# Attention stage of a twelve-stage kernel: scores computed again with keys on partitions, exponentials used as the stationary operand of the values product

## The chip, the cores and the metric

The kernel runs on one core of a Trainium2 chip. The metric is the device time of one execution in microseconds (us), as the median of several runs. Inside a core, TensorE (PE in the rows) multiplies matrices into PSUM, VectorE (DVE), ScalarE (ACT) and GpSimd (POOL) work elementwise, and each engine runs its own instruction stream in order and waits on semaphores for the others.

## The reference

The program is four "macaron" layers, each `x + 0.5*ffn(ln(x))`, `x + mixer(ln(x))`, `x + 0.5*ffn(ln(x))`, over x of shape (2, 512, 256) in float32. The change touches one of the twelve stages, the mixer of the second layer:

```
importance = (x @ Wi + bi)[..., 0]                 # one number per token
mask = importance > threshold, or among the top 32 # 0 or 1 per token
q = (x @ Wq + bq).reshape(B, S, 16, 16)
k = (x @ Wk + bk).reshape(B, S, 16, 16) * mask
v = (x @ Wv + bv).reshape(B, S, 16, 16) * mask
scores = einsum("bqhd,bkhd->bhqk", q, k) * 0.25
attn = softmax(scores, axis=-1)
out = einsum("bhqk,bkhd->bqhd", attn, v).reshape(B, S, H) @ Wo + bo
```

A masked token is not left out of the softmax: its score is 0 and its value 0. So it adds exp(0 - max) to the denominator and nothing to the numerator.

## The kernel before, in words

The stages run one after the other; at the start of each, `enter` makes every engine wait until all four have ended the stage before. A stage's last work is the layer norm of its result and the transposed copy `hT` that the next stage multiplies. In the attention stage the 1024 tokens are 8 query tiles of 128. Its first part (importance, ranking, q for all tokens, a gather of the selected tokens by one-hot products, k and v of at most 128 selected tokens for each half) fills `qT`, `kT` and `vv`. Heads have 16 features and are padded to 32 rows, four heads (r = 0..3) to 128 partitions and four such groups (m = 0..3). Then comes the part that is changed, the loop over the query tiles:

- `scores` (PE): 16 products of 32 rows, queries on the output's partitions, keys along the free axis, into four PSUM banks. DVE takes the maximum over keys of each head (`red`, one for each bank), clamps it and scales it by -0.25 (`ts`). ACT computes exp with that bias for each head by itself (16 activations of 128x128), summing into `dn`, and a small exp of the maxima for the 384 tokens that are not among the 128 keys.
- `scale` (DVE): denominators, a reciprocal, and the four 128x512 blocks of exponentials multiplied by it.
- `PT` (PE, ACT): 16 transposes, and four 128x512 copies out of PSUM, so that keys are on partitions.
- `av` (PE, ACT): 16 products with the 128x32 values as the stationary operand and 128 columns of `PT` moving, each into 32 partitions; one 128x512 copy to `oT`.
- `wo` (PE, DVE): four accumulated products with padded `Wo`, added to X. After it come the norm steps `na` (statistics on DVE, square root on ACT), `nb` (reciprocal and scaling on DVE) and `turn` (two transposes, and a copy to `hT`, by ACT for even tiles and DVE for odd ones).

`attn_order` writes out the order in which every engine meets these steps: each turn t of its outer loop takes one step of tile t - age for every age in a written list, which is the same list for all engines. PSUM has 8 banks, given out in turn by `ps.take`: a new use of a bank waits until the use eight before it was read (`frees`). Engine calls go through the helper lines L78 (`mm`), L82 (`tr`), L86 (`act`), L90 (`tt`), L94 (`ts`), L98 (`stt`), L102 (`red`), L106 (`rcp`), L110 (`copy`), L114 and L118 (norm statistics), so rows of the trace carry those lines. A float32 product is two rows (two passes) in the trace, a transpose one. Buffers are parts of a few large tensors, so a row names `work`, `wt`, `ering` or `ps`.

An earlier stage, `ret` (retention), has a product that will be spoken of: `o`, line L1288, with 128x128 scores stationary and the 17 columns of `va` (16 values and a column of ones) moving.

Of the kernel before, what the change touches and what calls it, by code (L numbers as in the profile page):

```python
# [6 lines left out]
ALU = mybir.AluOpType  # L7
# [192 lines left out]
def build(nc, D, out):  # L200
    ctx = ExitStack()
    with ctx:
# [101 lines left out]
        def ssd_weights(key, di, nh, wg):  # L304
# [15 lines left out]
                                         ("attn_wo", (4, 256), 0), ("attn_bq", (4,), 0), ("attn_bk", (4,), 0),  # L320
# [221 lines left out]
        def attn_order(si):  # L542
            todo, live, begun = [], [], set()

            def tile(t):
                for step in ("scores", "scale", "PT", "av", "wo"):
                    todo.append((step, t))
                    yield
                yield from after(todo, si, t, begun)

            for t in range(NT + 8):
                for age in (2, 0, 1, 3, 4, 5, 6, 7, 8, 9):
# [1057 lines left out]
        M4.vv = [carve("wt", (16, 32)) for _ in range(2)]  # L1610
        M4.vtmp = W(256)
        flat = [ering[:, j, i * 512:(i + 1) * 512] for j in range(5) for i in range(2)]
        M4.P = [carve("wt", (4, 128)) for _ in range(10)] + [a.rearrange("p (m n) -> p m n", m=4) for a in flat[:2]]
        M4.PT = [a.rearrange("p (m n) -> p m n", m=4) for a in flat[2:]]
        top["wt"] = keep_top
        M4.mx, M4.dn, M4.rc = ([W(16) for _ in range(4)] for _ in range(3))
        M4.oT = [W(4, 128) for _ in range(2)]
        s_lm = sig("before_in")

        def pe_attn(pe, si):  # L1620
# [38 lines left out]
            for s in order[si]:  # L1659
# [13 lines left out]
                elif s[0] == "PT":  # L1673
                    for r in range(4):
                        b = ps.take(pe, "PT", t, r)
                        pe.wait_ge(V, "P", t, r)
                        for m in range(4):
                            pe.tr(b[:, cols(m)], m_.P[(4 * t + r) % 12][:, m, :], ident)
                        pe.then_inc(PE, "PT", t, r)
                elif s[0] == "av":  # L1680
                    b = ps.take(pe, "av", t)
                    pe.wait_ge(V, "v", t // 4)
                    pe.wait_ge(A, "PT", t, 3)
                    for m in range(4):
                        for r in range(4):
                            pe.mm(b[32 * r:32 * r + 32, cols(m)], m_.vv[t // 4][:, 4 * m + r, :], m_.PT[(4 * t + r) % 8][:, m, :],
                                  True, True)
                    pe.then_inc(PE, "av", t)
                elif s[0] == "wo":
                    b = ps.take(pe, "wo", t)  # L1690
                    pe.wait_ge(A, "oT4", t)
                    for m in range(4):
                        pe.mm(b[:, 0:256], m_.oT[t % 2][:, m, :], wts["attn_wo"][:, m, :], m == 0, m == 3)
                    pe.then_inc(PE, "wo", t)

        def a_attn(a, si):
# [10 lines left out]
            for s in order[si]:  # L1707
                a_step(a, s)
                t = s[-1]
                if s[0] == "scores":  # L1710
                    mx, dn, rc = m_.mx[t % 4], m_.dn[t % 4], m_.rc[t % 4]
                    for r in range(4):
                        b, p = ps.of("score4", t, r), m_.P[(4 * t + r) % 12]
                        a.wait_ge(V, "mx", t, r)
                        if t >= 3:
                            a.wait_ge(PE, "PT", t - 3, r)
                        if t >= 4:
                            a.wait_ge(V, "rc", t - 4)
                        for m in range(4):
                            h = 4 * r + m  # L1720
                            a.act(p[:, m, :], b.ap[:, cols(m)], ACT.Exp, scale=0.25, bias=mx[:, h:h + 1],
                                  accum_out=dn[:, h:h + 1]).then_inc(A)
                        a.frees(b)
                    if t >= 4:
                        a.wait_ge(V, "P", t - 4, 3)
                    a.act(rc, mx, ACT.Exp).then_inc(A, "sums", t)
                elif s[0] == "PT":
# [1271 lines left out]
```

## Time and profile before

| | us |
|---|---|
| median of 3 runs | 2217.32 |
| lowest, highest | 2212.41, 2221.61 |
| the profiled execution | 2221.4 |
| its span, first to last instruction | 2219.6 |
| its mean granted TensorE clock, as a share of 2.4 GHz | 0.891 |

The page gives each engine's busy time and share of the span: PE 1803.6 (81%), DVE 1402.1 (63%), ACT 1231.9 (56%), POOL 978.2 (44%). These are means over twelve stages with different limits, so the loop is read from stretches of the timeline. The attention stage's tile loop lies at about 917 to 1008 us of the span, some 4% of it.

### The profile page before, as it was taken

Reading aid. Unit: us, or ns where it says so; the run is one execution under the profiler, and the core shown is the slowest. Engines: PE = TensorE matmul, PEld = TensorE weight load, DVE = VectorE, ACT = ScalarE, POOL = GpSimd, SP = SyncE. Lnnn points to the kernel's source line nnn. Section 1 sums busy time; section 2 is a strip of 40 time slices with the busy share of each in tenths; the row PEclk is TensorE's granted clock in tenths of the full one; section 3 lists DMA queues with packets and bytes.
Section 4 is the critical chain, followed back from the end, with each engine's and each line's share of the span. In section 5 each row is a group of like instructions: output and inputs, shape, how many; then the busy total and the mean of one; then the engine's idle time right before and its main releaser. Section 6 shows DMA issues by size and latency. Waiting matters only on the chain. (4 is left out here: it accounts for less than half of the span.)

```text
span 2219.6 us, 29685 instructions
## 1 busy us (share of the span) xinstructions
PE 1803.6 (81%) x10834; PEld 1472.0 (66%) x10834; DVE 1402.1 (63%) x3044; ACT 1231.9 (56%) x2439; POOL 978.2 (44%) x903
## 2 busy tenths in 40 slices
PE   3599757798479935578978999879999989898799
PEld 2388636677368823456856878757777767676688
DVE  4455545443455557667757766667787777776666
ACT  2167534445137721493286244487888788878543
POOL 2656642100556664003036121026777777779410
PEclk9889967789689966798989999899999999999799
DMA  9567521130257732000000201000000000000010
GB/s 339 204 209 252 176 70 29 27 133 1 87 169 255 243 102 67 1 1 1 1 0 1 85 24 35 1 19 15 20 25 19 25 20 24 20 10 13 35 47 31
DMA packets 95966, 157.45 MB, mean 71 GB/s; under 512 B 11716, under 2 KB 75332, under 8 KB 94660
## 3 DMA queue, kind: packets, MB, share of 16 engines
q1 hardware_dynamic: 86596, 130.27, 18.1%
q0 software_dynamic: 9216, 25.18, 3.6%
q8 instruction: 90, 1.47, 0.3%
q14 instruction: 64, 0.52, 0.1%
HBM read 112.42 MB, written 42.99 MB: 70 GB/s over the span
## 5 line engine op out<-in xcount | busy, mean ns | idle before, releaser
L78 PE MATMUL ps<-work_r 128*128 128x256 f32 (+2 forms) x1392 | 294.9, 304 | 24.4 <-POOL ering_r L90 18.1
L78 PE MATMUL ps<-H_r,wt_r 128*128 128x512 f32 (+1 forms) x732 | 290.6, 437 | 10.8 <-DVE wt_r L90 7.8
L90 DVE TENSOR_TENSOR work<-work,ps 128x512 f32<-128x512 f32 (+4 forms) x314 | 177.7, 566 | 154.7 <-ACT work L86 79.4
L86 ACT ACTIVATE work<-ps 128x512 f32<-128x512 f32 (+3 forms) x355 | 169.1, 497 | 167.9 <-PE ps L78 143.8
L78 PE MATMUL ps<-wt,work 128*128 128x256 f32 (+2 forms) x1144 | 242.4, 390 | 21.1 <-ACT work L86 13.7
L78 PEld LDWEIGHTS ps<-work_r 128*128 128x128 f32 (+1 forms) x1392 | 224.0, 190 | 45.2 <-DVE work L90 14.3
L90 POOL TENSOR_TENSOR ering_r<-ering,work_r 128x512 fp32r<-128x512 f32 (+1 forms) x120 | 183.2, 1532 | 126.4 <-ACT work_r L86 126.1
L78 PEld LDWEIGHTS ps<-wt,work 128*128 128x128 f32 (+1 forms) x1144 | 181.7, 214 | 49.4 <-ACT work L86 17.0
L78 PE MATMUL ps<-ering,work 128*64 128x128 f32 (+3 forms) x1728 | 191.5, 301 | 7.7 <-DVE ering L90 3.1
L98 DVE SCALAR_TENSOR_TENSOR wt<-ps,wt 128x511 f32<-128x511 f32 (+2 forms) x234 | 174.5, 748 | 36.2 <-ACT wt L86 30.5
L78 PE MATMUL ps<-ering_r,work_r 128*128 128x256 f32 (+1 forms) x806 | 193.4, 306 | 1.0 <-ACT work L86 1.0
L78 PEld LDWEIGHTS ps<-ering,work 128*64 128x64 f32 (+1 forms) x1728 | 150.1, 157 | 62.5 <-issue 27.7
L90 POOL TENSOR_TENSOR work<-work 128x256 f32<-128x256 f32 (+2 forms) x164 | 139.6, 853 | 117.2 <-ACT work L86 88.2
L86 ACT ACT_TABLE_LOAD x115 | 147.5, 1283 | 73.2 <-DVE ering L90 40.5
L78 PEld LDWEIGHTS ps<-H_r,wt_r 128*128 128x128 f32 (+1 forms) x732 | 141.2, 193 | 62.2 <-issue 19.2
L78 PE MATMUL ps<-hT_r,wt_r 128*128 128x512 f32 (+1 forms) x432 | 174.3, 403 | 0.0
L78 PE MATMUL ps<-wt,hT 128*128 128x8 f32 (+4 forms) x384 | 112.1, 438 | 58.4 <-DVE hT L110 16.8
L144 POOL DMA_INDIRECT xe<-H,ering x96 | 92.7, 965 | 116.7 <-DVE ering L110 52.9
L86 ACT ACTIVATE work_r<-work 48x256 fp32r<-48x256 f32 (+1 forms) x200 | 99.1, 495 | 78.8 <-DVE work L90 72.1
L90 DVE TENSOR_TENSOR ering<-ering 128x128 f32<-128x128 f32 (+2 forms) x162 | 135.0, 833 | 11.5 <-ACT ering L86 8.0
L86 ACT ACTIVATE lrs<-lmv,epsc 128x1 f32<-128x1 f32 x96 | 28.3, 295 | 200.5 <-DVE lmv L118 162.2
L144 POOL DMA_INDIRECT ering<-ye,get x96 | 93.3, 972 | 103.5 <-DVE X L98 72.3
(210 smaller groups left out, 4326.7 us busy)
## 6 DMA issues: line engine op xcount, KB each, us to landing
ering<-in_moe_w SPq DMA_DIRECT2D x85, 624.0 KB, 4.3
work<-xe SPq DMA_DIRECT2D x64, 256.0 KB, 4.3
ye<-work SPq DMA_DIRECT2D x64, 256.0 KB, 2.3
xe<-early SPq DMA_DIRECT2D x2, 4096.0 KB, 23.9
wt<-in_ssd_wg SPq DMA_DIRECT2D x64, 128.0 KB, 2.2
ye<-early SPq DMA_DIRECT2D x1, 4096.0 KB, 31.9
wt<-in_ssd_wg SPq DMA_DIRECT2D x8, 512.0 KB, 3.6
wt<-in_ret_fc SPq DMA_DIRECT2D x2, 1024.0 KB, 17.3
```

The costliest lines, as they stand in the source:

```text
L78: self.last = self.e.matmul(o, l, r, start=start, stop=stop, skip_group_check=True)
L86: self.last = self.e.activation(o, a, f, **kw)
L90: self.last = self.e.tensor_tensor(o, a, b, op)
L98: self.last = self.e.scalar_tensor_tensor(out=o, in0=a, scalar=s, in1=b, op0=op0, op1=op1, **kw)
L144: self.last = self.e.indirect_dma_start(out=out, out_offset=at(out_off), in_=in_, in_offset=at(in_off))
```

## The change

Of each tile, the maxima are taken as before, but nothing is exponentiated in that layout. The negated maxima are written at columns 16 to 19 of each of four groups of 32, PE transposes that tile once (`max`), and DVE adds it to `qT` (`qt`): the padded rows 16 to 19 of each 32 then hold the negated maxima. The padded rows of `kT` hold a one in the row of their own group m, and zeros. A second set of 16 products (`keys`), now with keys on the output's partitions, so gives scores minus the maximum. ACT exponentiates them in four 128x512 activations straight into `PT`. `av` has each head's 128x128 exponentials as the stationary operand and 17 columns of `vv` moving (16 values, a column of ones), so its output has queries on partitions and the sum of exponentials as 17th column. DVE divides there (`o4`, 128x256), PE turns the result in two transposes (`oT`), ACT copies it (128x256), and `wo` has two products in place of four. The steps and the list of ages are new.

```diff
@@ -543,13 +543,13 @@
             todo, live, begun = [], [], set()
 
             def tile(t):
-                for step in ("scores", "scale", "PT", "av", "wo"):
+                for step in ("scores", "max", "keys", "av", "oT", "wo"):
                     todo.append((step, t))
                     yield
                 yield from after(todo, si, t, begun)
 
             for t in range(NT + 8):
-                for age in (2, 0, 1, 3, 4, 5, 6, 7, 8, 9):
+                for age in (1, 0, 3, 1, 3, 2, 4, 5, 6, 7, 8, 9):
                     if age == 0 and t < NT:
                         live.append(tile(t))
                     if 0 <= t - age < NT:
@@ -1607,14 +1607,15 @@
...
-        M4.vv = [carve("wt", (16, 32)) for _ in range(2)]
+        M4.vv = [carve("wt", (16, 17)) for _ in range(2)]
         M4.vtmp = W(256)
-        flat = [ering[:, j, i * 512:(i + 1) * 512] for j in range(5) for i in range(2)]
-        M4.P = [carve("wt", (4, 128)) for _ in range(10)] + [a.rearrange("p (m n) -> p m n", m=4) for a in flat[:2]]
-        M4.PT = [a.rearrange("p (m n) -> p m n", m=4) for a in flat[2:]]
+        M4.qt = [carve("wt", (4, 128)) for _ in range(2)]
+        M4.mx = [carve("wt", (4, 32)) for _ in range(2)]
+        M4.o2 = [carve("wt", (256,)) for _ in range(2)]
         top["wt"] = keep_top
-        M4.mx, M4.dn, M4.rc = ([W(16) for _ in range(4)] for _ in range(3))
-        M4.oT = [W(4, 128) for _ in range(2)]
+        M4.PT = [ering[:, j, i * 512:(i + 1) * 512].rearrange("p (m n) -> p m n", m=4) for j in range(4) for i in range(2)]
+        M4.dn, M4.rc = ([W(16) for _ in range(4)] for _ in range(2))
+        M4.oT = [W(2, 128) for _ in range(2)]
         s_lm = sig("before_in")
 
...
                             pe.mm(ps.of("score4", t, r).ap[:, cols(m)], m_.qT[rows, m, cols(t)], m_.kT[rows, m, t // 4, :],
                                   True, True)
                     pe.then_inc(PE, "score4", t)
-                elif s[0] == "PT":
+                elif s[0] == "max":
+                    b = ps.take(pe, "max", t)
+                    pe.wait_ge(V, "mx", t)
+                    pe.tr(b[:, 0:128], m_.mx[t % 2].rearrange("p r c -> p (r c)"), ident)
+                    pe.then_inc(PE, "max", t)
+                elif s[0] == "keys":
                     for r in range(4):
-                        b = ps.take(pe, "PT", t, r)
-                        pe.wait_ge(V, "P", t, r)
-                        for m in range(4):
-                            pe.tr(b[:, cols(m)], m_.P[(4 * t + r) % 12][:, m, :], ident)
-                        pe.then_inc(PE, "PT", t, r)
+                        ps.take(pe, "keys", t, r)
+                    pe.wait_ge(V, "qt", t)
+                    for m in range(4):
+                        for r in range(4):
+                            rows = slice(32 * r, 32 * r + 32)
+                            pe.mm(ps.of("keys", t, r).ap[:, cols(m)], m_.kT[rows, m, t // 4, :], m_.qt[t % 2][rows, m, :],
+                                  True, True)
+                    pe.then_inc(PE, "keys", t)
                 elif s[0] == "av":
                     b = ps.take(pe, "av", t)
+                    pe.wait_ge(G, "ones column")
                     pe.wait_ge(V, "v", t // 4)
-                    pe.wait_ge(A, "PT", t, 3)
-                    for m in range(4):
-                        for r in range(4):
-                            pe.mm(b[32 * r:32 * r + 32, cols(m)], m_.vv[t // 4][:, 4 * m + r, :], m_.PT[(4 * t + r) % 8][:, m, :],
+                    for r in range(4):
+                        pe.wait_ge(A, "PT", t, r)
+                        for m in range(4):
+                            h = 4 * m + r
+                            pe.mm(b[:, h * 17:h * 17 + 17], m_.PT[(4 * t + r) % 8][:, m, :], m_.vv[t // 4][:, h, :],
                                   True, True)
                     pe.then_inc(PE, "av", t)
+                elif s[0] == "oT":
+                    b = ps.take(pe, "oT4", t)
+                    pe.wait_ge(V, "o4", t)
+                    for c in range(2):
+                        pe.tr(b[:, cols(c)], m_.o2[t % 2][:, cols(c)], ident)
+                    pe.then_inc(PE, "oT4", t)
                 elif s[0] == "wo":
                     b = ps.take(pe, "wo", t)
                     pe.wait_ge(A, "oT4", t)
-                    for m in range(4):
-                        pe.mm(b[:, 0:256], m_.oT[t % 2][:, m, :], wts["attn_wo"][:, m, :], m == 0, m == 3)
+                    for c in range(2):
+                        pe.mm(b[:, 0:256], m_.oT[t % 2][:, c, :], wts["attn_wo"][:, c, :], c == 0, c == 1)
                     pe.then_inc(PE, "wo", t)
...
                 t = s[-1]
-                if s[0] == "scores":
-                    mx, dn, rc = m_.mx[t % 4], m_.dn[t % 4], m_.rc[t % 4]
+                if s[0] == "keys":
+                    a.wait_ge(V, "mx", t)
+                    if t >= 4:
+                        a.wait_ge(V, "dn", t - 4)
+                    a.act(m_.rc[t % 4].rearrange("p (r m) -> p r m", r=4), m_.mx[t % 2][:, :, 16:20], ACT.Exp, scale=0.25)
+                    a.then_inc(A, "rest", t)
                     for r in range(4):
-                        b, p = ps.of("score4", t, r), m_.P[(4 * t + r) % 12]
-                        a.wait_ge(V, "mx", t, r)
-                        if t >= 3:
-                            a.wait_ge(PE, "PT", t - 3, r)
-                        if t >= 4:
-                            a.wait_ge(V, "rc", t - 4)
-                        for m in range(4):
-                            h = 4 * r + m
-                            a.act(p[:, m, :], b.ap[:, cols(m)], ACT.Exp, scale=0.25, bias=mx[:, h:h + 1],
-                                  accum_out=dn[:, h:h + 1]).then_inc(A)
-                        a.frees(b)
-                    if t >= 4:
-                        a.wait_ge(V, "P", t - 4, 3)
-                    a.act(rc, mx, ACT.Exp).then_inc(A, "sums", t)
-                elif s[0] == "PT":
-                    for r in range(4):
-                        b = ps.of("PT", t, r)
-                        a.wait_ge(PE, "PT", t, r)
+                        b = ps.of("keys", t, r)
+                        a.wait_ge(PE, "keys", t)
                         if t >= 2:
                             a.wait_ge(PE, "av", t - 2)
-                        a.act(m_.PT[(4 * t + r) % 8], b.ap.rearrange("p (m n) -> p m n", m=4), ACT.Copy)
+                        a.act(m_.PT[(4 * t + r) % 8], b.ap.rearrange("p (m n) -> p m n", m=4), ACT.Exp, scale=0.25)
                         a.then_inc(A, "PT", t, r).frees(b)
-                elif s[0] == "av":
-                    b = ps.of("av", t)
-                    a.wait_ge(PE, "av", t)
+                elif s[0] == "oT":
+                    b = ps.of("oT4", t)
+                    a.wait_ge(PE, "oT4", t)
                     if t >= 2:
                         a.wait_ge(PE, "wo", t - 2)
-                    a.act(m_.oT[t % 2], b.ap.rearrange("p (m n) -> p m n", m=4), ACT.Copy).then_inc(A, "oT4", t).frees(b)
+                    a.act(m_.oT[t % 2], b.ap[:, 0:256].rearrange("p (c n) -> p c n", c=2), ACT.Copy)
+                    a.then_inc(A, "oT4", t).frees(b)
...
-                v.ts(m_.vbc[:, h, :], iota, m_.nb[:, h:h + 1], ALU.is_lt).then_inc(V)
+                v.ts(m_.vbc[:, h, :], iota, m_.nb[:, h:h + 1], ALU.is_lt, wts["attn_bk"][:, 4:5], ALU.max).then_inc(V)
...
-            v.wait_ge(G, "kv0")
+            for mx in m_.mx:
+                v.memset(mx, 0.0).then_inc(V)
...
                 if s[0] == "scores":
-                    mx = m_.mx[t % 4]
-                    if t >= 4:
-                        v.wait_ge(A, "sums", t - 4)
+                    mx = m_.mx[t % 2][:, :, 16:20]
+                    if t >= 2:
+                        v.wait_ge(A, "rest", t - 2)
+                        v.wait_ge(PE, "max", t - 2)
+                    v.wait_ge(V)
                     for r in range(4):
                         b = ps.of("score4", t, r)
                         v.wait_ge(PE, "score4", t)
-                        v.red(mx[:, 4 * r:4 * r + 4], b.ap.rearrange("p (m n) -> p m n", m=4), ALU.max).then_inc(V)
-                        v.wait_ge(V)
-                        v.ts(mx[:, 4 * r:4 * r + 4], mx[:, 4 * r:4 * r + 4], 0.0, ALU.max, -0.25, ALU.mult)
-                        v.then_inc(V, "mx", t, r)
-                elif s[0] == "scale":
+                        v.red(mx[:, r, :], b.ap.rearrange("p (m n) -> p m n", m=4), ALU.max).then_inc(V).frees(b)
+                    v.wait_ge(V)
+                    v.ts(mx, mx, 0.0, ALU.max, -1.0, ALU.mult).then_inc(V, "mx", t)
+                elif s[0] == "max":
+                    b = ps.of("max", t)
+                    v.wait_ge(PE, "max", t)
+                    if t >= 2:
+                        v.wait_ge(PE, "keys", t - 2)
+                    v.wait_ge(A, "q", t // 4, 3)
+                    v.tt(m_.qt[t % 2], m_.qT[:, :, cols(t)], bc(b.ap[:, 0:128].unsqueeze(1), [128, 4, 128]), ALU.add)
+                    v.then_inc(V, "qt", t).frees(b)
+                elif s[0] == "av":
+                    b, o2 = ps.of("av", t), m_.o2[t % 2]
+                    po = b.ap[:, 0:272].rearrange("p (h d) -> p h d", d=17)
                     dn, rc = m_.dn[t % 4], m_.rc[t % 4]
-                    v.wait_ge(A, "sums", t)
-                    v.stt(dn, rc, 384.0, dn, ALU.mult, ALU.add).then_inc(V)
+                    v.wait_ge(PE, "av", t)
+                    v.wait_ge(A, "rest", t)
+                    v.stt(dn.rearrange("p (m r) -> p m r", r=4), rc.rearrange("p (r m) -> p m r", r=4), 384.0,
+                          po[:, :, 16].rearrange("p (m r) -> p m r", r=4), ALU.mult, ALU.add).then_inc(V, "dn", t)
                     v.wait_ge(V)
-                    v.rcp(rc, dn).then_inc(V, "rc", t)
+                    v.rcp(dn, dn).then_inc(V)
                     v.wait_ge(V)
-                    for r in range(4):
-                        p = m_.P[(4 * t + r) % 12]
-                        v.tt(p, p, bc(rc[:, 4 * r:4 * r + 4].unsqueeze(2), [128, 4, 128]), ALU.mult).then_inc(V, "P", t, r)
+                    if t >= 2:
+                        v.wait_ge(PE, "oT4", t - 2)
+                    v.tt(o2.rearrange("p (h d) -> p h d", d=16), po[:, :, 0:16], bc(dn.unsqueeze(2), [128, 16, 16]), ALU.mult)
+                    v.then_inc(V, "o4", t).frees(b)
...
-                g.memset(a, 0.0).then_inc(G, "kv0")
+                g.memset(a[:, :, 16:17], 1.0).then_inc(G, "ones column")
...
+    place = np.arange(128)[:, None] % 32
+    spare = np.concatenate([place == 16 + np.arange(4), place >= 16], 1).astype(np.float32)
+    bk = np.concatenate([cols(pad_heads(I["L1_attn_bk"][None])[0]), np.zeros((128, 1), np.float32)], 1)
+    o["attn_bq"], o["attn_bk"] = cols(pad_heads(I["L1_attn_bq"][None])[0]), np.where(place < 16, bk, spare)
+    o["attn_wv"], o["attn_wo"] = rows(I["L1_attn_Wv"]), rows(I["L1_attn_Wo"])
```

What an engine meets in a row, with helper names as above. First PE, one turn in the middle of the loop. In the kernel before the L82 row is 16 transposes (`PT`), the next row `scores`, then `av` (outputs of 32 partitions) and `wo`:

```order
L82 MATMUL ps<-cst,wt 128x128 x16
L78 MATMUL ps<-wt,work 128x128 x16
L78 MATMUL ps<-ering,wt 32x128 x16
L78 MATMUL ps<-wt,work 128x256 x4
L82 MATMUL ps<-cst,wt 128x128 x16
L78 MATMUL ps<-wt,work 128x128 x16
```

The same place of the changed kernel, where the rows are the turn of the maxima, `scores` of the next tile, `oT`, `keys` (`ps<-wt`), `wo` and `av` (`128x17`):

```order
L82 MATMUL ps<-cst,wt 128x128
L78 MATMUL ps<-wt,work 128x128 x16
L82 MATMUL ps<-cst,wt 128x128 x2
L78 MATMUL ps<-wt 128x128 x16
L78 MATMUL ps<-wt,work 128x256 x2
L78 MATMUL ps<-wt,ering 128x17 x16
L82 MATMUL ps<-cst,wt 128x128
L78 MATMUL ps<-wt,work 128x128 x16
```

The 16 transposes and two of four `wo` products are gone, 16 `keys` products and three transposes are new, and `av` has become 16 narrow products that stand last in the turn.

Then DVE in the changed kernel, from the scaling by the denominators (`o4`, out of PSUM) of one tile to that of the next, with a norm between; the 128x512 row is `qt`, on which `keys` waits:

```order
L90 TENSOR_TENSOR wt<-ps,work 128x256
L114 BN_STATS lst<-X 128x6
L118 BN_AGGR lmv<-lst 128x2
L106 RECIPROCAL lrs<-lrs 128x1
L94 TENSOR_SCALAR H<-X,lmv,lrs 128x256
L90 TENSOR_TENSOR wt<-work,ps 128x512
L102 TENSOR_REDUCE wt<-ps 128x4 x4
L94 TENSOR_SCALAR wt<-wt 128x4x4
L90 TENSOR_TENSOR X<-X,ps 128x256
L98 SCALAR_TENSOR_TENSOR work<-work,ps 128x16
L106 RECIPROCAL work<-work 128x16
L90 TENSOR_TENSOR wt<-ps,work 128x256
```

So `qt` stands behind the division of an older tile and its norm steps, and the reductions stand behind `qt`.

Last ACT, one turn of the changed kernel from tile 4 on (the two table loads are for the norm's square root and back for the exponentials, and `lrs` is that square root):

```order
L86 ACT_TABLE_LOAD
L86 ACTIVATE lrs<-lmv,epsc 128x1
L86 ACTIVATE work<-ps 128x256
L86 ACT_TABLE_LOAD
L86 ACTIVATE work<-wt 128x16
L86 ACTIVATE ering<-ps 128x512 x4
```

The 16 activations of 128x128 are gone; 10 table loads stand in the loop in place of 6.

## Rows read from the trace of the kernel before

**Rows 1.** The page: the span.

```profile
span 2219.6 us, 29685 instructions
```

**Rows 2.** Stretches of the loop: us, engines' busy time (instructions), PEclk, DMA.

```profile
920.00:930.00 10.00, 3.28 (x16) 3.28 (x16) 7.77 (x20) 10.00 (x61) 0.00 (x0) 0.73 0.00 0
960.00:970.00 10.00, 7.49 (x120) 5.68 (x116) 7.12 (x18) 9.50 (x40) 0.00 (x0) 1.00 0.01 2
980.00:990.00 10.00, 7.83 (x90) 6.02 (x87) 7.29 (x19) 9.96 (x41) 0.00 (x0) 0.87 0.01 2
```

**Rows 3.** Timeline of ACT: start us, us, engine, line, operation, count, idle before.

```profile
934.17 0.37 ACT L86 ACTIVATE wt<-ps,work 128x128 f32<-128x128 f32 x1 [1.17 <-DVE work L94]
939.78 2.26 ACT L86 ACTIVATE ering<-ps 128x512 f32<-128x512 f32 x4
943.66 0.37 ACT L86 ACTIVATE wt<-ps,work 128x128 f32<-128x128 f32 x1 [1.62 <-DVE work L94]
968.24 1.28 ACT L86 ACT_TABLE_LOAD   x1
```

**Rows 4.** Timeline of PE, the loop and the next stage's first products.

```profile
915.56 3.89 PE L78 MATMUL ps<-wt,work 128*128 128x256 f32 x72
959.77 1.17 PE L78 MATMUL ps<-wt,work 32*128 32x128 f32 x32 [0.52 <-ACT work L86]
960.87 1.08 PE L78 MATMUL ps<-ering,wt 128*32 128x128 f32 x32
961.88 2.00 PE L78 MATMUL ps<-wt,work 128*128 128x256 f32 x8
965.52 2.44 PE L82 MATMUL ps<-cst,wt 128*128 128x128 f32 x16 [1.64 <-ACT ering L86]
979.64 2.09 PE L78 MATMUL ps<-wt,work 32*128 32x128 f32 x32 [2.93 <-ACT work L86]
1007.75 5.46 PE L78 MATMUL ps<-wt,hT 128*128 128x256 f32 x12 [0.56 <-PE ps L82]
```

**Rows 5.** Timeline of DVE in the loop.

```profile
961.00 0.69 DVE L102 TENSOR_REDUCE work<-ps 128x4 f32<-128x512 f32 x1 [2.19 <-PE ps L78]
964.19 0.17 DVE L98 SCALAR_TENSOR_TENSOR work<-work 128x16 f32<-128x16 f32 x1
964.39 0.25 DVE L106 RECIPROCAL work<-work 128x16 f32<-128x16 f32 x1
964.68 2.50 DVE L90 TENSOR_TENSOR wt<-wt,work 128x512 f32<-128x512 f32 x4
967.43 0.42 DVE L114 BATCH_NORM_STATS2 lst<-X 128x6 f32<-128x256 f32 x1
967.88 0.18 DVE L118 BATCH_NORM_AGGREGATE lmv<-lst 128x2 f32<-128x6 f32 x1
1007.22 0.42 DVE L110 COPY hT<-ps 128x256 f32<-128x256 f32 x1 [0.78 <-PE ps L82]
```

**Rows 6.** The narrow products of `ret` (`o`), form by form, in 517.1 to 521.6.

```profile
L78 PE MATMUL ps<-work 128*128 128x17 f32 x32 | 3.7, 262 | 0.0
```

**Rows 7.** Stretches of `ret` with narrow products, and behind them; columns as in Rows 2.

```profile
441.03:449.40 8.37, 8.37 (x41) 8.37 (x41) 0.00 (x0) 2.81 (x5) 0.00 (x0) 0.50 1.02 322
517.11:521.50 4.39, 4.39 (x42) 4.38 (x40) 0.91 (x3) 0.00 (x0) 0.00 (x0) 1.00 0.00 0
470.60:473.00 2.40, 2.40 (x25) 2.40 (x23) 0.00 (x0) 2.33 (x5) 0.00 (x0) 1.00 0.00 0
473.00:475.00 2.00, 2.00 (x16) 2.00 (x16) 0.00 (x0) 1.96 (x3) 0.00 (x0) 0.76 0.00 0
475.00:477.50 2.50, 2.50 (x13) 2.50 (x14) 0.00 (x0) 0.24 (x1) 0.00 (x0) 0.50 0.03 7
477.50:480.00 2.50, 2.50 (x14) 2.50 (x13) 2.01 (x7) 0.00 (x0) 0.00 (x0) 0.50 0.00 0
480.00:483.00 3.00, 3.00 (x25) 3.00 (x25) 2.44 (x7) 1.57 (x5) 0.00 (x0) 0.85 0.00 0
```

More of the change, by code:

```diff
@@ L319, in build @@
         wload["attn"] = weights("attn", [("attn_wq", (2, 512), 0), ("attn_wk", (2, 512), 0), ("attn_wv", (2, 256), 0),
-                                         ("attn_wo", (4, 256), 0), ("attn_bq", (4,), 0), ("attn_bk", (4,), 0),
+                                         ("attn_wo", (2, 256), 0), ("attn_bq", (4,), 0), ("attn_bk", (5,), 0),
                                          ("attn_wi", (2,), 0), ("attn_bi", (1,), 1), ("attn_bv", (256,), 1),
@@ L2957, in layout @@
     o["attn_wq"], o["attn_wk"] = rows(pad_heads(I["L1_attn_Wq"])), rows(pad_heads(I["L1_attn_Wk"]))
-    o["attn_bq"], o["attn_bk"] = cols(pad_heads(I["L1_attn_bq"][None])[0]), cols(pad_heads(I["L1_attn_bk"][None])[0])
-    o["attn_wv"], o["attn_wo"] = rows(I["L1_attn_Wv"]), rows(pad_heads(I["L1_attn_Wo"].T).T)
+    place = np.arange(128)[:, None] % 32
[3 more added lines that the diff above has]
+    o["attn_wv"], o["attn_wo"] = rows(I["L1_attn_Wv"]), rows(I["L1_attn_Wo"])
     o["attn_wi"] = cols(I["L1_attn_Wi"][:, 0])
```

## The prediction

> **What bounds the kernel now.** I read the page first: a span of 2219.6 us [rows 1] with no engine full over it, so the means decide nothing, and the question is what ends the waits inside one stage. The busy times by stretch come next. In the tile loop ACT is the full engine: 10.00, 9.50 and 9.96 of 10 us, while PE has 3.28, 7.49 and 7.83 [rows 2]. The same rows show the granted clock of TensorE moving between 0.73 and 1.00. ACT's timeline gives the period: one tile's exponentials start at 934.17, the next one's at 943.66, 9.5 us later [rows 3]. Of these, 5.6 us are the 16 activations and their sums (934.17 to 939.78), 2.26 the four copies, and 1.62 a wait for a maximum on DVE. That wait is a wait for PE, whose scores need banks that the copies free: the reduction at 961.00 waited 2.19 us for PE [rows 5]. From the fifth tile on ACT also loads a table twice a turn, 1.28 us each [rows 3], and the turns are about 11 us. The loop starts with the first scores: the row at 915.56 ends at 919.45 with two score products of 1.1 us, so at 917.2 [rows 4]. It ends with the last copy to `hT` at 1007.64 [rows 5]. That is 90.4 us, and every engine waits there for the next stage, so what the loop gains or loses goes whole into the time. The part of the stage ahead of the loop I leave unchanged: two memsets on DVE join it while DVE waits for the k products, and bounds of 1 us either way cover it.
>
> **ACT.** It loses the 5.6 us of small activations. Left for a tile are four 128x512 exponentials, priced as the copies they replace (2.26), a 256-wide copy (about 0.4), a few tenths for the two small ones, and two table loads (2.6): 5.6 us where 7.9 stood, and 10 table loads instead of 6 in the loop. A turn will be 8 us at least, so ACT stops being the bound. The second load of a turn stands behind the copy of `oT` and ahead of the exponentials; beside it run `keys` and the wait ahead of them. If that cover went, the exponentials would come up to 1 us late, still beside `wo` and the narrow products (4.5 us). I take nothing.
>
> **PE, at full clock.** `scores` take 1.1 us (959.77 to 960.87), and `keys` the same, being again 16 products of 32 rows into four banks. `wo` has two of the four products in 2.00 us, so 1.0 [rows 4]. The 16 transposes (2.44 us, 0.15 each) go and three come, 0.5 us with their latency. `av` took 1.0 (960.87 to 961.88). In its place come 16 products with a full 128x128 stationary operand and 17 columns. Their very form stands in `ret`: 32 rows in 3.7 us [rows 6], and in the stretch 517.11 to 521.50 40 loads in 4.39 us, 0.11 each [rows 7], so 3.5 us for 32. PE has thus 7.1 us a turn, where it had 2.4 + 1.1 + 1.0 + 2.0 = 6.5: the removed transposes are more than paid back by the narrow products.
>
> **DVE, and what the next turn waits for.** DVE loses three of its four 128x512 multiplications (2.50 us for four) and gains `qt`, with 5 to 6 us of work a turn. But it is in the chain. `keys` wait for `qt`, and `qt` stands behind the division of the tile whose `av` has just ended and behind the norm. Also, the fourth bank of `keys` is the one that the next tile's first scores were written to eight uses before, and that is freed by the first reduction, which stands behind `qt`. From the end of `av` to the start of `keys`: 0.17 + 0.25 + 0.42 for the division, 0.42 + 0.18 + 0.15 + 0.42 for the norm steps, 0.69 for `qt`, 0.69 for the reduction [rows 5] (with `qt` priced as a 512-wide pass), together 3.4, with a 256-wide copy every second turn (0.2) 3.6 us. PE's own work beside it (a transpose, scores, two transposes) is 1.6 us, so PE waits 2 us. The turn is 3.6 + 1.1 + 1.0 + 3.5 = 9.2 us with the norm, 8.0 without.
>
> **The sum at full clock.** From the first scores to the end of the first narrow products: scores 1.1, reductions and clamp 2.9, scores of the second tile 1.2, reductions 2.9, scores and `keys` 2.1, narrow 3.5: 13.7. Then two turns of 8.0, three of about 8.8 (the first of them has half a norm), one without scores (8.7), one without `keys` (7.2), and the end (division, `oT`, `wo`, norm, `hT`) 7.7: 79.7 us against 90.4, 11 us less.
>
> **The clock.** The rows speak against that sum. In `ret`, PE is busy for 8.37 of 8.37 us from 441.03 on, nearly all of it in narrow products, and the clock stays at 0.50, 1.2 GHz [rows 7]. A stream of them that began at full clock fell by itself: 1.00 in 470.6 to 473, 0.76 in 473 to 475, 0.50 from 475 on, with PE busy without a gap. It came back only after some 3 us of 128-column products (0.50 in 477.5 to 480, 0.85 in 480 to 483). The new loop puts 3.5 us of narrow products into every turn, 2 us of wait into most, and dense products only for 2.1 us (`keys`, `wo`) and 1.1 us (`scores`) at full clock. I expect the clock to fall in or behind the narrow products, to stay low over `scores`, `keys` and `wo`, and to come back, if it does, where the next narrow products begin.
> At half clock `scores` and `keys` take 2.0 each (979.64: 2.09), `wo` 1.8 (12 rows in 5.46, so 4 in 1.8) [rows 4], the narrow products 8.37 x 32/40 = 6.7 [rows 7]. `scores` at half clock stay inside DVE's 3.6 us; `keys` and `wo` add 0.9 + 0.8 a turn, 14 for eight, and the head adds 2.5: 16.5 us. Each narrow stream at half clock adds 3.2, all eight 26. The bounds of the loop are so 79.7 (never low) and 122.2 (always low); between them lies 96.2, where only the narrow products run at full clock. A stream that comes in low stays low (the row at 441.03), one that comes in full falls late, so I take a third of the eight as low, nearer to the recovery that the row at 480 shows: 79.7 + 16.5 + 8.6 = 104.8 us, 14.4 more than before, with a mean granted clock near 0.65 to 0.7 in the loop.
> The Trainium skill (TensorE: Matmul & The Clock Gate, Part 1: The HAM clock gate) says that the gate follows how busy TensorE has been and that activity releases it. By that rule a TensorE without long pauses would hold the full clock and the loop would take its 79.7 us; the trace doesn't agree where busy means occupied, since it was at 0.50 through 8.37 us of unbroken work. The rule is the first rival below.
>
> The profiled execution took 2221.4 us, 4.1 over the median of the runs, 2217.3. 2221.4 + 14.4 = 2235.8, and against the median 2231.
>
> **Rivals.**
> *The clock holds* (faster): PE is never idle for more than some 2 us in a turn, and before the change the clock was 1.00 over 960 to 970 with PE busy in 7.49 of 10 us [rows 2]. Then the loop takes 79.7, and the time is 2206.5. Against it stand the falls inside unbroken narrow streams. It decides wherever fewer than two or three of the turns fall low. Chance 0.20.
> *The clock falls and comes back every turn, ahead of the narrow products*: 96.2 us, +5.8, 2223; if it does so in half of the turns, about -3, 2214. For it speaks that `keys` and `wo` are 3.8 us of dense work at half clock, more than the some 3 us behind 477.5; against it, that a recovery must fall just there. Chance 0.23.
> *It never comes back*: PE runs 6.7 us of narrow products out of a turn of 14 and is in the state of the row at 441.03 throughout. 122.2 us, +31.8, 2249. Chance 0.12.
> *DVE's chain is longer than counted* (`qt` reads PSUM with a repeated pattern that no row shows): between 0.42, the pass of half its width, and twice 0.69, so -0.3 or +0.7 us a turn, 2 us less or 6 more. It goes with any of the others and widens the range.
>
> **How the numbers follow.** The likeliest case, some of the narrow streams low, has 0.45, and by itself 2222 to 2240. What a measurement of this kernel can tell from no change is about 0.5%, 11 us, so slower begins at 2228. The likeliest case is slower in 0.36 and the same in 0.09; the never-recovering one slower (0.12); the recovering one the same (0.21) or faster (0.02); the held clock faster in 0.13 and the same in 0.07, since its 11 us lie at the bound. Faster 0.15, same 0.37, slower 0.48. The range reaches down to the held clock with a little for the runs' own spread, and up to 2242, leaving most of the last case out.
>
> **What would show it.** In the profile after: PEclk well below 1 in the loop, falling during rows of 128x17 (0.11 us each at full, 0.21 at half); ACT busy for some 5 of 9 us instead of 9.5 of 10; PE waiting about 2 us ahead of each group of `keys` for DVE; turns of 9 us where the clock holds and 11 to 14 where not; the loop near 105 us. The prediction is wrong if the clock stays at 1.00 over the narrow rows, if these take less than 0.11, or if the reductions no longer stand between `qt` and `keys`. The rest of the program should keep its durations and only shift.

## The result: 22 us slower, and the profile after

| | before | changed |
|---|---|---|
| median, us | 2218.17 (10 runs, 2212.41 to 2223.24) | 2240.56 (10 runs, 2236.81 to 2243.15) |
| the profiled execution | 2221.4 | 2233.81 |
| its span | 2219.6 | 2232.0 |
| the tile loop in it | 90.4 | 112.95 |
| granted clock in the loop | 0.86 | 0.58 |

The ratio of the changed kernel's time to that of the kernel before is 1.0100, with a 95% interval of 1.0088 to 1.0113: 22.4 us slower. The forecast was 2231 (2205 to 2242), with slower as the likeliest sign. The spans of the two profiled executions lie only 12.4 us apart: the one of the changed kernel was lower than all of its timed runs, the one of the kernel before 3.2 us over its median. The loop accounts for +22.5; the rest of the program took 10 us less in the changed kernel's execution, part of it ahead of the loop (first scores at 913.0 instead of 917.2). No edit lies in that rest beyond some memsets and the padding of two operands. Over all nine profiles of this document the span without the loop lies between 2117.0 and 2129.2 us, so one pair of them cannot place a difference there. The loop can be compared: in each of the eight changed programs the loop's difference from 90.4 is within 2.5 us of the difference of the medians. So the loop carries the difference of the medians.

The page of the changed kernel, span and busy times; against [rows 1] PE gained 34 us of busy time (1803.6 before), and ACT lost 40 (1231.9 before):

```profile
span 2232.0 us, 29629 instructions
PE 1837.3 (82%) x10954; PEld 1504.3 (67%) x10954; DVE 1386.9 (62%) x3006; ACT 1191.4 (53%) x2187; POOL 977.3 (44%) x903
```

The loop as one stretch, before the change; columns as in [rows 2]:

```profile
917.20:1007.60 90.40, 60.45 (x722) 48.19 (x720) 61.13 (x159) 75.77 (x321) 0.00 (x0) 0.86 0.00 1
```

The same stretch of the changed kernel, and some of its ten-microsecond slices:

```profile
913.00:1025.95 112.95, 100.53 (x841) 87.15 (x840) 46.46 (x118) 35.85 (x69) 0.00 (x0) 0.58 0.00 1
920.00:930.00 10.00, 8.73 (x119) 8.02 (x115) 5.64 (x11) 4.23 (x9) 0.00 (x0) 0.66 0.01 2
960.00:970.00 10.00, 10.00 (x60) 9.19 (x57) 1.44 (x5) 3.69 (x7) 0.00 (x0) 0.50 0.01 2
990.00:1000.00 10.00, 8.30 (x73) 7.19 (x72) 3.18 (x10) 5.18 (x9) 0.00 (x0) 0.67 0.01 2
```

The loop has changed its bound. ACT fell from 75.8 of 90.4 us to 35.9 of 113, and DVE from 61.1 to 46.5. PE rose from 60.5 to 100.5 and is busy for 10.00 of 10 us in 960 to 970, at a clock of 0.50. The two slices of [rows 2] that stood at 1.00 and 0.87 (960 to 970, 980 to 990) are both at 0.50 now.

The timeline of PE in the changed kernel (start us, us, engine, line, operation, names and shapes, count, idle before). `128x17` are the narrow products, `ps<-wt 32*128` the `keys`, `32x128` from `wt,work` the `scores`, `128x256` the products of `wo`:

```profile
917.41 2.09 PE L78 MATMUL ps<-wt,work 32*128 32x128 f32 x32
...
926.58 3.91 PE L78 MATMUL ps<-wt,ering 128*128 128x17 f32 x32
...
937.37 4.05 PE L78 MATMUL ps<-wt,ering 128*128 128x17 f32 x32
...
948.62 6.85 PE L78 MATMUL ps<-wt,ering 128*128 128x17 f32 x32
...
955.69 2.09 PE L78 MATMUL ps<-wt,work 32*128 32x128 f32 x32
...
958.79 2.09 PE L78 MATMUL ps<-wt 32*128 32x128 f32 x32 [0.38 <-DVE wt L102]
960.81 2.08 PE L78 MATMUL ps<-wt,work 128*128 128x256 f32 x4
962.67 6.85 PE L78 MATMUL ps<-wt,ering 128*128 128x17 f32 x32
...
976.95 6.85 PE L78 MATMUL ps<-wt,ering 128*128 128x17 f32 x32
...
991.43 3.75 PE L78 MATMUL ps<-wt,ering 128*128 128x17 f32 x32
...
1002.01 3.86 PE L78 MATMUL ps<-wt,ering 128*128 128x17 f32 x32
...
1010.24 6.85 PE L78 MATMUL ps<-wt,ering 128*128 128x17 f32 x32
```

Each of the eight narrow streams is at one of two levels: 3.75 to 4.05 us (four of them) or 6.85 us (the other four). Around them `scores` and `keys` stand at 1.93 to 2.09, where [rows 4] have 1.17, and `wo` at 1.70 to 2.08, where half of the 2.00 of [rows 4] was counted. From one stream to the next it is 14.1 us where the stream is low (948.62 to 962.67) and about 11 where it is not (926.58 to 937.37).

The clock over two of these streams, and behind the first (columns as in [rows 2]):

```profile
937.40:940.30 2.90, 2.90 (x29) 2.90 (x27) 0.42 (x1) 0.62 (x2) 0.00 (x0) 1.00 0.00 0
941.20:946.70 5.50, 5.12 (x69) 4.13 (x68) 4.11 (x9) 0.49 (x2) 0.00 (x0) 0.50 0.00 0
948.70:955.30 6.60, 6.60 (x33) 6.60 (x32) 0.42 (x1) 1.53 (x2) 0.00 (x0) 0.50 0.00 0
```

The four streams of 6.85 us did not fall: the clock was at 0.50 ahead of them and stayed there to their end. The four others had it back in `wo` or in their first half microsecond, and behind every one of them it was at 0.50 again: it fell in their last microsecond.

The form row of the narrow products over the loop (busy us, mean ns):

```profile
L78 PE MATMUL ps<-wt,ering 128*128 128x17 f32 x256 | 43.0, 320 | 0.0
```

DVE in one turn of the changed kernel, from the division to the reductions; against [rows 5]:

```profile
955.51 0.18 DVE L98 SCALAR_TENSOR_TENSOR work<-work,ps 128x16 f32<-128x16 f32 x1 [6.22 <-PE ps L78]
955.72 0.26 DVE L106 RECIPROCAL work<-work 128x16 f32<-128x16 f32 x1
956.01 0.43 DVE L90 TENSOR_TENSOR wt<-ps,work 128x256 f32<-128x256 f32 x1
...
956.90 0.66 DVE L90 TENSOR_TENSOR wt<-work,ps 128x512 f32<-128x512 f32 x1
957.95 2.48 DVE L102 TENSOR_REDUCE wt<-ps 128x4 f32<-128x512 f32 x4 [0.39 <-PE ps L78]
```

`qt`, the 128x512 addition, takes 0.66 us (0.68 in the other turns), and DVE is now the one that waits: 6.22 us for the narrow products. In a turn of ACT the table load is over before its product is there:

```profile
958.85 1.28 ACT L86 ACT_TABLE_LOAD   x1
...
960.93 2.06 ACT L86 ACTIVATE ering<-ps 128x512 f32<-128x512 f32 x4 [0.58 <-PE ps L78]
```

### The profile page after: what moved, and what is told of

Its sections match the earlier page's. It is cut to its first block and busy times, and to the rows that moved or that the text cites. A ratio compares the mean times of both kernels' runs of the same rounds, so it can differ in the third digit from the quotient of the medians.

```text
span 2232.0 us, 29629 instructions
## 1 busy us (share of the span) xinstructions
PE 1837.3 (82%) x10954; PEld 1504.3 (67%) x10954; DVE 1386.9 (62%) x3006; ACT 1191.4 (53%) x2187; POOL 977.3 (44%) x903
## 5 line engine op out<-in xcount | busy, mean ns | idle before, releaser
L78 PE MATMUL ps<-H_r,wt_r 128*128 128x512 f32 (+1 forms) x732 | 289.4, 435 | 10.7 <-DVE wt_r L90 7.8
L78 PEld LDWEIGHTS ps<-work_r 128*128 128x128 f32 (+1 forms) x1392 | 223.1, 189 | 43.0 <-ACT work_r L86 12.4
L86 ACT ACTIVATE ering<-ps 128x512 f32<-128x512 f32 (+1 forms) x210 | 114.4, 596 | 47.0 <-PE ps L78 46.4
```

Source lines behind the costliest of these rows:

```text
L78: self.last = self.e.matmul(o, l, r, start=start, stop=stop, skip_group_check=True)
L86: self.last = self.e.activation(o, a, f, **kw)
```

## The experiments

My theory was that the narrow products let the clock fall, and that the low clock is the whole loss. The rivals were that the chain through DVE (division, norm, `qt`, reductions) lengthened the turn whatever the clock, and that some other edit of the change costs the time. Each run was timed beside the kernel before, whose median was 2214.83 for the 128 and 64 columns, the new order and both together, and 2215.93 for the other three. Each ratio is against that kernel in the same rounds, and each profile shows one execution.

### The values product with 128 columns

The 17 columns of the next heads and then zeros are streamed as well. Each product overwrites what the one before put too far to the right, so the 17 wanted columns are the same; the order of the heads in PSUM is changed for it. (`vf` is the memory of `vv` as one row of 272 columns, with zeros behind them. The diffs from here on show the main lines of an edit.)

```diff
-                            pe.mm(b[:, h * 17:h * 17 + 17], m_.PT[(4 * t + r) % 8][:, m, :], m_.vv[t // 4][:, h, :],
+                            o = 17 * (4 * r + m)
+                            pe.mm(b[:, o:o + WIDE], m_.PT[(4 * t + r) % 8][:, m, :], m_.vf[t // 4][:, h * 17:h * 17 + WIDE],
```

> The changed kernel with one edit: the products of the exponentials with the values move 128 columns instead of 17 (the 111 further ones are computed and overwritten or not read), at the same number of stationary loads. Clock theory (the narrow stream lets TensorE's clock fall, and the low clock is what costs): more work, but the loop falls from 113 us to 80 to 85, its granted clock rises from 0.57 to over 0.9, and the median comes to about 2210, some 30 below the changed kernel and 8 below the kernel before. Rival, the chain through DVE (keys behind the query sum and the first reduction): nothing in it changes, the time stays at 2240 or rises by 2. Rival, more PE work as such: 2240 plus 0.3 us a tile, 2243.

Measured: 2213.83 us (12 runs), ratio 0.9996 (0.9981 to 1.0011). Its loop, and some of PE's timeline in it:

```profile
914.10:1005.70 91.60, 71.98 (x841) 63.47 (x840) 46.41 (x118) 35.42 (x69) 0.00 (x0) 0.87 0.00 1
```

```profile
931.38 1.17 PE L78 MATMUL ps<-wt,work 32*128 32x128 f32 x32
...
933.82 1.17 PE L78 MATMUL ps<-wt 32*128 32x128 f32 x32 [0.90 <-DVE wt L102]
934.92 1.13 PE L78 MATMUL ps<-wt,work 128*128 128x256 f32 x4
935.89 3.73 PE L78 MATMUL ps<-wt,ering 128*128 128x128 f32 x32
...
939.67 1.17 PE L78 MATMUL ps<-wt,work 32*128 32x128 f32 x32
...
960.25 1.17 PE L78 MATMUL ps<-wt 32*128 32x128 f32 x32 [1.94 <-DVE wt L102]
961.36 2.07 PE L78 MATMUL ps<-wt,work 128*128 128x256 f32 x4
```

Seven and a half times as many columns, and the stream takes 3.73 us, as little as the best narrow one (3.75). The clock over the loop rises from 0.58 to 0.87, the loop falls from 112.95 to 91.6, and the whole loss goes. The median is 4 us over the 2210 expected; the loop missed the 80 to 85 us, and its clock the 0.9. A turn at full clock is 8.3 us (931.38 to 939.67), near the 8.0 of the sum. The wait for DVE ahead of `keys` is longer than in the changed kernel, 0.90 to 1.94 us, and the time is lower, so this wait was not what made the changed kernel slow. The DVE rival falls, since this kernel's DVE steps and their order are the same (46.41 us of work against 46.46).

### The same with 64 columns

> As the 128-column variant, with 64 moving columns instead of 17. Clock theory: the clock stays up in part of the turns; the time lies between 2210 and 2240, at 2225 give or take 8, with a granted clock in the loop between 0.57 and that of the 128-column run. Chain theory and more-work theory: 2240 to 2242.

Measured: 2217.29 us (12 runs), ratio 1.0001 (0.9986 to 1.0016). The loop:

```profile
913.50:1006.30 92.80, 74.15 (x841) 64.71 (x840) 46.41 (x119) 35.42 (x69) 0.00 (x0) 0.83 0.00 1
```

Seven of its eight streams took 3.68 to 4.10 us, one 6.93. So 64 columns do nearly what 128 do, and the time lies at the edge of what was expected. One of the seven and the slow one, by the clock:

```profile
933.70:937.20 3.50, 3.50 (x34) 3.50 (x32) 0.42 (x1) 1.15 (x3) 0.00 (x0) 1.00 0.00 0
990.60:997.30 6.70, 6.70 (x34) 6.70 (x33) 0.42 (x1) 0.00 (x0) 0.00 (x0) 0.50 0.00 0
```

### The same with 32 columns

> As the changed kernel, with 32 moving columns in the values product instead of 17. Clock theory, with the number of columns streamed per stationary load as what keeps the clock: between the 17-column kernel (2240) and the 64-column one (2217): 2232 give or take 6, and a granted clock in the loop of 0.6 to 0.8. Rival, any width over 17 is enough: 2217. Rival, the gain of the wide variants came from another effect of the edit (the order of the heads in the output): 2217 as well.

Measured: 2243.93 us (6 runs), ratio 1.0121 (1.0103 to 1.0139). The 2232 expected missed by 12 us. One of its streams and its loop:

```profile
973.23 6.87 PE L78 MATMUL ps<-wt,ering 128*128 128x32 f32 x32
```

```profile
920.30:1037.00 116.70, 104.09 (x842) 90.60 (x842) 46.44 (x119) 36.18 (x70) 0.00 (x0) 0.56 0.00 1
```

Five of the eight streams are low (6.87 or 6.88), and it is at least as slow as with 17 columns (1.0100). The other three behave as there: behind each the clock is at 0.50 again, as in 938 to 943. This kernel shares every other edit with the two above (the order of the heads in PSUM, the memsets, a product that overlaps the one before), so the width alone made them fast. Both rivals of the expectation, at 2217, fall with it.

### 64 columns, 47 of them zero

Each head has 64 columns of its own here, 17 and then zeros.

```diff
-        M4.vv = [carve("wt", (16, 17)) for _ in range(2)]
+        M4.vf = [carve("wt", (16, WIDE)) for _ in range(2)]
+        M4.vv = [a[:, :, 0:17] for a in M4.vf]
```

> As the 64-column variant, but the 47 further columns are zeros. If the clock follows how many columns stream, whatever they hold: as with real columns, 2217, clock in the loop about 0.83. If it follows the switching in the array (the data): as the 17-column kernel, 2240, clock about 0.58.

Measured: 2221.99 us (12 runs, 2208.31 to 2230.66), ratio 1.0022 (1.0002 to 1.0043). Two of its streams:

```profile
937.71 3.68 PE L78 MATMUL ps<-wt,ering 128*128 128x64 f32 x32
...
983.00 6.93 PE L78 MATMUL ps<-wt,ering 128*128 128x64 f32 x32
```

The first six streams of that execution took 3.68 (the first 4.26), the last two 6.93 and 6.92, and the clock over its loop of 94.0 us was 0.81. Columns of zeros keep most of the effect: the median is 6.1 us over the kernel before, against 28 with 32 columns. Whether real numbers do a little better than zeros stays open: its runs are spread over 22 us and so reach down to those of the run with real columns, and the profiled execution, 2213.07, was one of the lower ones, so the slower ones may have had more low streams than two.

### The changed kernel with the maxima turned in their own turn

If the chain through DVE were the cost, another order of the steps would help with 17 columns too. `max` of a tile goes ahead of `av`, so `qt` is no longer behind a division. The reductions, the first of which frees a bank that `keys` need, still are.

```diff
-                for age in (1, 0, 3, 1, 3, 2, 4, 5, 6, 7, 8, 9):
-                    if age == 0 and t < NT:
+                for age in (0, 3, 1, 3, 0, 2, 4, 5, 6, 7, 8, 9):
+                    if age == 0 and t < NT and len(live) == t:
```

> The changed kernel with another order: the maxima of a tile are turned and added to the queries in the same turn as its scores, ahead of the older tile's values product, so keys never wait for DVE; the 17-column products stay. Clock theory: the clock stays low, TensorE is busy for nearly all of a turn at that level, and only its waits of 0.4 to 1.3 us go: 3 to 6 us less, 2235. Chain theory: the 2 us of chain a turn are what costs, so 12 to 16 us less, 2226.

Measured: 2236.13 us (6 runs), ratio 1.0097 (1.0079 to 1.0115). The loop:

```profile
912.80:1026.80 114.00, 100.73 (x841) 87.85 (x840) 46.62 (x118) 35.86 (x69) 0.00 (x0) 0.59 0.00 1
```

Little or nothing came of it: a ratio of 1.0097 where the changed kernel had 1.0100, and a loop of 114.0 us at a clock of 0.59, with PE as busy as before (100.7). The clock theory had given 2235, the chain 2226. The 3 to 6 us that the clock theory had counted for shorter waits did not show either. The order had little to remove: the waits ahead of `keys` for the reductions were 2.1 us in all in the changed kernel and 1.6 here, and those for the maxima (L94) rose from 4.2 to 6.5. So it is the run with 128 columns that decides against the chain, and this one agrees with it.

### Both: 128 columns and the new order

> Both edits: 128 moving columns and the early turn of the maxima. Clock theory: at full clock the chain is what ends the turn, so here the order pays: turns of about 8 us instead of 9.2, a loop of about 74 us, 2202. Chain theory: as the order alone, 2226 to 2228. If the two effects only added, 2240 less 30 less 5, 2205.

Measured: 2209.64 us (12 runs, 2202.68 to 2213.99), ratio 0.9972 (0.9957 to 0.9986). The loop and one turn:

```profile
914.00:999.50 85.50, 68.55 (x841) 59.92 (x840) 46.54 (x119) 35.23 (x69) 0.00 (x0) 0.90 0.00 1
```

```profile
960.68 1.17 PE L78 MATMUL ps<-wt 32*128 32x128 f32 x32 [1.33 <-DVE wt L102]
961.79 1.14 PE L78 MATMUL ps<-wt,work 128*128 128x256 f32 x4
...
962.91 3.74 PE L78 MATMUL ps<-wt,ering 128*128 128x128 f32 x32
```

This one beats both kernels: 5.2 us under the one before by the medians, 0.28% by the ratio, with the interval clear of 1. The 2202 expected, from a loop of 74 us, was missed all the same. The order that did nothing with 17 columns takes 6.1 us out of the loop with 128 (91.6 to 85.5) and 4.2 off the median. The longest wait ahead of `keys` is 1.33 where it was 1.94, and `wo` behind it takes 1.14 where it had slowed to 2.07.

One of its last streams does what no narrow one did: it comes in at the low clock and gets the full one back some 3 us later, within itself:

```profile
986.37 5.21 PE L78 MATMUL ps<-wt,ering 128*128 128x128 f32 x32
```

```profile
986.40:989.00 2.60, 2.60 (x14) 2.60 (x13) 0.42 (x1) 0.00 (x0) 0.00 (x0) 0.50 0.00 0
989.70:991.40 1.70, 1.70 (x17) 1.70 (x17) 0.00 (x0) 0.00 (x0) 0.00 (x0) 1.00 0.00 0
```

### 128 columns, and `keys` ahead of `scores`

```diff
-                for age in (1, 0, 3, 1, 3, 2, 4, 5, 6, 7, 8, 9):
-                    if age == 0 and t < NT:
+                for age in (4, 1, 0, 4, 0, 2, 5, 6, 7, 8, 9):
+                    if age == 0 and t < NT and len(live) == t:
```

> 128 moving columns, and a third order of a turn: oT of an older tile, keys, scores of the next tile, wo, the turn of its maxima, values product last; keys find their queries ready and their banks long free, so at full clock TensorE has no wait for DVE left. If the chain through DVE (0.5 to 1.3 us a turn ahead of keys in the early-turn variant) is what is left once the clock holds: turns of 7.6 to 7.9 us, one more turn at the end, a loop of 82 to 84 us against 85.5, a median 2 to 4 us below that variant, 2206. Rival, the drain and the head bound the rest: no gain, or 2 us lost by the longer end, 2210 to 2212. The clock theory has no other claim here than that PEclk stays at 0.9 or more.

Measured: 2227.52 us (6 runs), ratio 1.0046 (1.0029 to 1.0063). It was meant to be the best at 2206 and missed by 21 us. What PE waited for in its loop (us in total, times, longest), and one such wait:

```profile
PE ps L82 <- DVE wt L94: 18.0, 8, 3.0
PE ps L78 <- ACT work L86: 7.8, 6, 2.0
```

```profile
949.43 0.30 PE L82 MATMUL ps<-cst,wt 128*128 128x128 f32 x1 [3.01 <-DVE wt L94]
```

The wait ahead of `keys` is gone but for two of 0.8 and 0.9 us in the head, and another one came for it: the transpose of the maxima now stands right behind the scores, with at most `wo` of an old tile between, and waits up to 3.01 us for the four reductions. That is 18.0 us in eight waits, with 7.8 more for ACT. The loop:

```profile
919.60:1020.10 100.50, 68.80 (x841) 61.38 (x840) 46.59 (x119) 32.62 (x67) 0.00 (x0) 0.90 0.00 1
```

So it also shows a slow loop with a high clock: the two costs are separate. Three of its streams (5.42, 5.36 and 5.36 us) were low in their middle and at full clock again at their end.

## Why the prediction came out as it did

The loop of the changed kernel can be put beside the sum piece by piece, by the starts and ends in PE's timeline: the head (913.0 to the end of the first stream) took 17.3 us against 13.7 in the full-clock sum, the next turns 10.9, 14.1, 14.1, 14.3, 11.4 and 10.7 against 8.0, 8.0, 8.8, 8.8, 8.8 and 8.7, the turn without `keys` 11.2 against 7.2, and the end 9.0 against 7.7. The differences sum to 33.2, and 79.7 + 33.2 = 112.9.

- **The narrow products' price.** Forecast 3.5 us at full clock and 6.7 at half; measured 3.75 to 4.05 and 6.85. The rows of `ret` carried over, though a fifth of the 40 rows behind the 8.37 us, and a third of the 48 from 470.6 to 477.5, moved 68 columns and not 17. The Trainium skill (TensorE: Matmul & The Clock Gate, LDWEIGHTS (loading the stationary operand)) gives a load of 128 columns as 128/1.2, 107 ns. The trace is near that at full clock (3.73 us for 32 loads, 0.117 each, with 128 columns moved beside them) and not at the low level (6.85 for 32, 0.214).
- **How many streams are low: the step that was mis-sized.** The prediction took "a third of the eight as low" and 8.6 us for it. Four of eight were low: 43.0 us of narrow products against 28.0, so 15.0. That is 6.4 us of the 8.1 by which the loop exceeded 104.8. At the forecast's own price of 3.2 each, four low streams are 12.8, so 4.2 of the 6.4 come from the count and 2.2 from streams a little longer than priced (3.75 to 4.05 for 3.5, 6.85 for 6.7). The experiment with 32 columns had five low.
- **The dense work at half clock.** Forecast +16.5 us. What is left of the 33.2 is 18.2, which also holds every error of the full-clock sum. `scores`, `keys` and `wo` ran at half clock nearly throughout, as foreseen, and the head with them (+3.6 against +2.5). Where the clock came back it did so just where the prediction had put it, ahead of or at the start of the narrow products. The mean clock was 0.58 and not 0.65 to 0.7.
- **The full-clock sum.** With 128 columns a turn took 8.3 us, then 8.8 with half a norm, where the forecast had 8.0 and 8.8. (By its own terms the sum was a little short: the chain gave 9.2 for a turn with the norm, and 8.8 was added.) That kernel still took 91.6 us instead of 79.7: its head was 17.1 us, with a clock of 0.70 over it, and three turns took 10.5 to 11.0, with waits of 1.6 to 1.9 us for DVE and a clock of 0.50 behind each of them. So the rival "the clock holds" was not reached in this order even with 128 columns. That the waits made these dips is not shown: with both edits two waits of 0.79 and 1.07 us stood ahead of a low stretch too (986.37).
- **DVE and ACT.** `qt` took 0.66 to 0.68 us against 0.69 counted, so that rival added nothing. The foreseen wait of 2 us ahead of `keys` was 0.38 to 0.60 in five turns and 1.31 in one, since PE's own half-clock work covered DVE; it showed itself once the clock was up (0.90 to 1.94). The table loads stayed covered.
- **The rule of the first rival.** PE was busy in 10.00 of 10 us from 960 on, and the clock stood at 0.50. This is what the row at 441.03 [rows 7] had shown. By the Trainium skill (TensorE: Matmul & The Clock Gate, Part 1: The HAM clock gate) activity releases the gate. The trace doesn't agree with that if activity means that TensorE is occupied.
- **From the profile to the median.** +14.4 forecast for the loop, +22.5 in the profile, +22.4 between the medians. That these two agree to 0.1 us is chance, as executions differ by more. The range held the time by 1.4 us; the likeliest case's own range (2222 to 2240) just missed it. The mechanism was the foreseen one, and that the size fell inside the range was partly luck.

Shown by the runs is that with more columns streamed per load (64 or 128) the clock stays up and the loss goes, and by the run with 32 that nothing else in that edit does it. The traces also show where it acts. With 17 or 32 columns no stream left the clock at the full level: of the 24 in the three kernels (the changed one, the new order, the 32 columns) ten had it back at their start, one lost it in its first half microsecond, and behind all of them it was at 0.50. With 64 columns 13 of 16 streams had it at their end, two of them only from about a microsecond behind their start on, and the three others stayed low throughout. With 128 columns it was at the full level at the end of all 24. How the chip weighs the columns is not shown. Why the clock came back ahead of one narrow stream and not ahead of the next, with the same work around them, stays open too.

## What to carry to other kernels

Before turning a product around so that the large operand becomes stationary and the moving one has a few columns, look in the trace for such products and read the granted clock over them: the time per product may hold while the clock falls, and then the dense products near them take nearly twice as long (2.09 us for 1.17 here). Where the stream takes as long for 17 columns as for 128, as here, moving 64 or 128 of them costs nothing measurable (3.68 and 3.73 us against 3.75). In this kernel 128 gave back 23 us (from 22.4 over the kernel before to 1.0 under it). Shortening the waits paid only once the clock was up: the same new order was worth 6 us of loop with 128 columns (4 of the median) and nothing clear with 17.

## What the runs showed of the hardware

- Against 128x128 float32 stationary operands, streams of 17 and 32 columns ran at the low clock from start to end in four and five of eight cases, of 64 columns in one (two with 47 of them zero, in an execution 9 us under its median), and of 128 in none. TensorE was occupied without a gap in all of these streams.
- Narrow streams that had the full clock lost it: it stood at 1.00 over 937.40 to 940.30 of the changed kernel and at 0.50 over 941.20 to 946.70, and so behind each of the four. Over a stream of 64 columns it was 1.00 from 933.70 to 937.20.
- A stream of 128 columns that came in low recovered within itself: 0.50 over 986.40 to 989.00 and 1.00 from 989.70 on, 5.21 us in all. Its like were 4.50 and 4.89 us (the kernel with 128 columns alone) and 5.23. Within narrow streams the clock rose in the first half microsecond or not at all, and one of 64 columns stayed at 0.50 over 6.70 us.
- A stream takes the same at full clock for 17, 32, 64 and 128 columns: 3.75, 3.76, 3.68 and 3.73 us at best.
- At the low clock the stream is longer whatever its width: 6.85, 6.88 and 6.93 us for 17, 32 and 64 columns. So there too the width adds next to nothing up to 64 columns.
- Columns of zeros kept most of the effect: with 47 of 64 columns zero the clock was 0.81 over the loop, against 0.83 with real ones and 0.58 with 17 columns.
